# A two-block Flamingo kernel on one core: a fourth weight buffer, GpSimd's sorting queue in another order, and the last sum on GpSimd

**Profiler page.** The page is one execution under the profiler, slowest core; times in us unless marked ns, Lnnn a source line. Parts: engine busy times, 40 slices in busy tenths (PEclk is TensorE's granted clock), DMA queues, the critical chain, the costliest instruction groups (busy, mean ns, idle before and its releaser), DMA issues.

```text
span 437.7 us, 7403 instructions
## 1 busy us (share of the span) xinstructions
PE 320.0 (73%) x2346; PEld 258.7 (59%) x2347; DVE 260.6 (60%) x844; ACT 197.0 (45%) x394; POOL 155.0 (35%) x267
## 2 busy tenths in 40 slices
PE   2398884543578999999999998741489988898900
PEld 1277773103327888878778785531278878787800
DVE  5748885798947879788898886244032221222117
ACT  1146663639325575766656565501143434343300
POOL 4241111803515012131543725667033444344420
PEclk9969995655556899999999999955599999999965
DMA  7335735550100110110111200002556676657245
GB/s 190 134 144 226 309 98 72 76 116 22 36 0 7 36 33 19 28 28 19 45 30 42 54 2 26 22 27 58 158 151 211 169 226 189 206 161 221 90 158 153
DMA packets 30617, 43.75 MB, mean 100 GB/s; under 512 B 5075, under 2 KB 24086, under 8 KB 30198
## 3 DMA queue, kind: packets, MB, share of 16 engines
q1 hardware_dynamic: 25798, 35.71, 28.4%
q0 software_dynamic: 3008, 6.23, 4.5%
q10 hardware_dynamic: 1776, 1.38, 1.0%
HBM read 21.99 MB, written 15.01 MB: 85 GB/s over the span
## 4 chain that ended last, share of the span: by engine, by line
PE 39%; issue 21%; POOL 16%; DVE 14%; DMA 7%; ACT 2%; DVEq 0%; POOLq 0%; SPq 0%
PE bank L1351 35%; POOL y_rows L639 10%; DMA k_all<-k_hi 3%; DVE x L1322 2%; POOL k_all L310 2%; POOL sorted_rows L590 1%; DVE nmax L1129 1%; DMA y_in<-y_rows 1%; DVE xn L876 1%; DMA sorted_rows<-token_row,place 1%; POOL rstd L483 1%; PE bank L1377 1%; POOL x L531 1%; PE bank L1589 1%; DMA x<-in_x 1%
## 5 line engine op out<-in xcount | busy, mean ns | idle before, releaser
L796 ACT ACTIVATE probs<-bank 128x512 f32<-128x512 f32 x128 | 71.0, 596 | 40.1 <-PE bank L1351 39.9
L1129 DVE TENSOR_REDUCE nmax<-bank 128x2 f32<-128x512 f32 x128 | 82.4, 684 | 7.9 <-PE bank L1351 7.1
L811 ACT ACTIVATE hid<-bank,wbuf 128x256 f32<-128x256 f32 x92 | 39.6, 474 | 67.7 <-PE bank L1351 67.7
L639 POOL DMA_INDIRECT y_rows<-yout,to_row x46 | 44.0, 957 | 69.8 <-DVE yout L1311 62.5
L1351 PE MATMUL bank<-q_st,k_quad 128*128 128x256 f32 x256 | 56.0, 309 | 0.7 <-ACT probs L796 0.7
L1351 PE MATMUL bank<-k_quad,q_st 128*128 128x256 f32 x256 | 54.0, 299 | 2.7 <-DVE nmax L1129 1.8
L1351 PE MATMUL bank<-xg_t,wbuf 128*128 128x256 f32 x184 | 47.0, 400 | 11.5 <-DMA wbuf<-in_moe_pack 10.3
L1351 PEld LDWEIGHTS bank<-q_st,k_quad 128*128 128x128 f32 x256 | 38.6, 192 | 14.3 <-ACT probs L796 8.7
L1351 PEld LDWEIGHTS bank<-xg_t,wbuf 128*128 128x128 f32 x184 | 34.2, 196 | 18.3 <-DMA wbuf<-in_moe_pack 12.4
L1351 PE MATMUL bank<-wbuf,hid 128*128 128x128 f32 x368 | 44.7, 275 | 0.0
L1351 PEld LDWEIGHTS bank<-k_quad,q_st 128*128 128x128 f32 x256 | 41.3, 201 | 4.7 <-DVE nmax L1129 2.9
(11 more groups left out here) (224 smaller groups left out, 596.3 us busy)
## 6 DMA issues: line engine op xcount, KB each, us to landing
wbuf<-in_moe_pack SPq DMA_DIRECT2D x23, 578.0 KB, 4.0
sorted_rows<-zeros SPq DMA_DIRECT2D x15, 572.0 KB, 4.2
k_quad<-k_all SPq DMA_DIRECT2D x64, 48.0 KB
xg<-sorted_rows SPq DMA_DIRECT2D x23, 132.0 KB, 3.4
ctx_in<-in_ctx SPq DMA_DIRECT2D x8, 128.0 KB, 2.9
x<-in_x SPq DMA_DIRECT2D x4, 256.0 KB, 5.1
k_all<-k_hi SPq DMA_DIRECT2D x16, 64.0 KB
k_all<-k_lo SPq DMA_DIRECT2D x16, 64.0 KB
```

What stands on the lines that cost most here:

```text
L639: pool.indirect_dma_start(out=y_rows[:, :], out_offset=bass.IndirectOffsetOnAxis(ap=to_row[n % 4][:, i:i + 1], axis=0), in_=yout[n % 3][:, ...
L796: act.activation(probs[quad % 2][:, j, :, :], bank[2 + j % 2][:, :] .rearrange("p (r s) -> p r s", r=2), ACT.Exp, scale=SC1)\
L811: act.activation(hid[n % 2][:, ch, :], bank[ch][:, 0:SLOT], ACT.Gelu, bias=wbuf[n % 3][:, B1P + ch:B1P + ch + 1]).then_inc(sem("gelued"), 1)
L1129: dve.tensor_reduce(nmax[m.par][:, gp, qt, :, j], bank[QUERY_BANKS[u % 3]][:, :].rearrange("p (r s) -> p r s", r=2), AX.X, ALU.max, negate ...
```

**Old kernel.**

| what | value |
|---|---|
| time, median of 3 runs (lowest, highest) | 439.57 us (439.3, 442.41) |
| profiled execution, its own time | 440.16 us |
| its span, first to last instruction | 437.7 us |
| TensorE busy | 320.0 us (73%) |
| VectorE busy | 260.6 us (60%) |
| ScalarE busy | 197.0 us (45%) |
| GpSimd busy | 155.0 us (35%) |
| HBM traffic | 21.99 MB read, 15.01 MB written |

**Task.**

```python
x = x + tanh(g_xattn[0]) * causal_attention(norm(x), ctx)          # one head
x = x + tanh(g_ffn[0])   * quantized_gated_ffn(norm(x))            # 352 hidden
x = x + tanh(g_xattn[1]) * attention_16_heads(norm(x), ctx)
x = x + tanh(g_ffn[1])   * moe(norm(x))

def moe(xf):                                                       # 8 experts, hidden 512
    scores, idx = top_k(xf @ gate_w + gate_b, 2)
    g = softmax(scores)                                            # two shares for each token
    for e in range(8):
        y = gelu(xf @ w1[e] + b1[e]) @ w2[e] + b2[e]
        out += share_of(e)[:, None] * y                            # 0 where e was not chosen
```

**Change tried.** Four things change. There are four weight buffers instead of three, and the first four weight loads are issued before SyncE waits for the sorted rows, which are then loaded four in a row. In GpSimd's loop `choose` of a block comes one turn earlier and stands behind `fourth_norm` and ahead of `sort_rows`; at n = 8 the norm now stands ahead of the scatters. In TensorE's step 8 the gates and ranks go from slot 0 to slot 3. The product of `fourth_norm` is two instructions, one for each copy, and the sorting scatters wait for both. Block 3 of the last sum is done by GpSimd (`add_last`) in place of VectorE.

```diff
+WB = 4
...
-        wbuf = [sb(f"wbuf{i}", [P, PACK], scope=d) for i in range(3)]
+        wbuf = [sb(f"wbuf{i}", [P, PACK], scope=d) for i in range(WB)]
...
-                if n >= 3:
-                    sp.wait_ge(sem("y_ready"), n - 2)
+                if n >= WB:
+                    sp.wait_ge(sem("y_ready"), n - WB + 1)
...
             sp.wait_ge(sem("tiles_set"), 2)
-            load_weights(0)
+            for n in range(WB):
+                load_weights(n)
             for i in range(2):
                 sp.wait_ge(sem(f"rows_sorted{i}"), 64 * (BATCH // 2))
-            for n in range(3):
+            for n in range(4):
                 load_rows(n)
-            for n in range(1, 3):
-                load_weights(n)
-            for n in range(3, NT):
+            for n in range(4, NT):
                 load_rows(n)
                 load_weights(n)
...
-                full = [P, 2, 2, DM]
-                pool.tensor_tensor(rows_b[:, :, :, 0:DM], centred[:, :, :].unsqueeze(2).broadcast_to(full),
-                                   rstd[b.par][:, 0:2].unsqueeze(2).unsqueeze(3).broadcast_to(full), ALU.mult)\
-                    .then_inc(sem("xn4_ready"), 1)
+                for k, ready in ((0, "xn4_ready"), (1, "rows_named")):
+                    pool.tensor_tensor(rows_b[:, :, k, 0:DM], centred[:, :, :],
+                                       rstd[b.par][:, 0:2].unsqueeze(2).broadcast_to(full), ALU.mult)\
+                        .then_inc(sem(ready), 1)
...
-                if n >= 3:
-                    choose(pool, n - 3)
-                if n == BATCH:
-                    sort_rows(n - 3)
-                fourth_norm(Step(0, n - 1, BATCH))
-                if 3 <= n < BATCH:
+                fourth_norm(Step(0, n - 1, BATCH))
+                if 2 <= n < BATCH:
+                    choose(pool, n - 2)
+                if n >= 3:
                     sort_rows(n - 3)
...
+            def add_last():
+
+                k = NBLK - 1
+                pool.wait_ge(sem("v_step"), 14)
+                pool.wait_ge(sem(f"y_landed{k}"), 16)
+                for i in range(BT):
+                    for j in range(2):
+                        yb = y_in[k][:, i, j, :]
+                        ins = pool.tensor_scalar(yb, yb, weight[:, BT * k + i, j:j + 1], 0.0, ALU.mult, ALU.add)
+                ins.then_inc(sem("x_last"), 1)
+                xb = x[:, k * BLK:(k + 1) * BLK].rearrange("p (i d) -> p i d", d=DM)
+                for j in range(2):
+                    pool.wait_ge(sem("x_last"), j + 1)
+                    pool.tensor_tensor(xb, y_in[k][:, :, j, :], xb, ALU.add).then_inc(sem("x_last"), 1)
...
-            for k in range(NBLK):
+            for k in range(NBLK - 1):
                 add_sums(k)
...
-                    if is_step(s, BATCH) and k == 0:
+                    if is_step(s, BATCH) and k == 3:
                         pe.wait_ge(sem("s_maxed"), 16 * BATCH)
```

More of the change, by code:

```diff
@@ L417, in load_weights @@
                 e = sp.value_load(tile_expert[0:1, n:n + 1], min_val=0, max_val=EXPERTS - 1)
-                if n >= 3:
-                    sp.wait_ge(sem("y_ready"), n - 2)
-                sp.dma_start(wbuf[n % 3][:, :], t["moe_pack"][ds(e, 1)].rearrange("o p n -> (o p) n"))\
-                  .then_inc(sem(f"w_landed{n % 3}"), 16)
+                if n >= WB:
+                    sp.wait_ge(sem("y_ready"), n - WB + 1)
+                sp.dma_start(wbuf[n % WB][:, :], t["moe_pack"][ds(e, 1)].rearrange("o p n -> (o p) n"))\
+                  .then_inc(sem(f"w_landed{n % WB}"), 16)
             def load_rows(n):
@@ L450, in _, with store @@
             load_sums(2)
-            for k in range(NBLK):
-                sp.wait_ge(sem("x_final"), 2 * k + 2)
+            def store(k):
                 sp.dma_start(out_tiles[:, BT * k:BT * k + BT, :], x3d[:, BT * k:BT * k + BT, :])\
                   .then_inc(sem("stored"), 16)
+            for k in range(NBLK - 1):
+                sp.wait_ge(sem("x_final"), 2 * k + 2)
+                store(k)
+            sp.wait_ge(sem("x_last"), 3)
+            store(NBLK - 1)
             sp.wait_ge(sem("stored"), 16 * NBLK)
@@ L645, in _ @@
                 scatter(n)
+            def add_last():
[11 more added lines that the diff above has]
+                    pool.tensor_tensor(xb, y_in[k][:, :, j, :], xb, ALU.add).then_inc(sem("x_last"), 1)
+            add_last()
         @block.scalar
@@ L805, in _ @@
             for n in range(NT):
-                act.wait_ge(sem(f"w_landed{n % 3}"), 16 * (n // 3 + 1))
+                act.wait_ge(sem(f"w_landed{n % WB}"), 16 * (n // WB + 1))
                 for ch in range(HC):
@@ L811, in _ @@
                     act.activation(hid[n % 2][:, ch, :], bank[ch][:, 0:SLOT],
-                                   ACT.Gelu, bias=wbuf[n % 3][:, B1P + ch:B1P + ch + 1]).then_inc(sem("gelued"), 1)
+                                   ACT.Gelu, bias=wbuf[n % WB][:, B1P + ch:B1P + ch + 1]).then_inc(sem("gelued"), 1)
             def load_sums(k):
@@ L1307, in weigh @@
                 dve.wait_ge(sem("y_done"), n + 1)
-                dve.wait_ge(sem(f"w_landed{n % 3}"), 16 * (n // 3 + 1))
+                dve.wait_ge(sem(f"w_landed{n % WB}"), 16 * (n // WB + 1))
                 if n >= 3:
@@ L1312, in weigh @@
                                   bank[4 + n % 2][:, 0:SLOT].rearrange("p (i d) -> p i d", d=DM),
-                                  wbuf[n % 3][:, B2P:B2P + DM].unsqueeze(1).broadcast_to([P, 2, DM]), ALU.add)\
+                                  wbuf[n % WB][:, B2P:B2P + DM].unsqueeze(1).broadcast_to([P, 2, DM]), ALU.add)\
                    .then_inc(sem("y_ready"), 1)
@@ L1658, in hidden @@
             def hidden(n):
-                pe.wait_ge(sem(f"w_landed{n % 3}"), 16 * (n // 3 + 1))
+                pe.wait_ge(sem(f"w_landed{n % WB}"), 16 * (n // WB + 1))
                 pe.wait_ge(sem("xg_t_ready"), n + 1)
@@ L1665, in hidden @@
                     mm(bank[ch][:, 0:SLOT],
-                       wbuf[n % 3][:, ch * P:(ch + 1) * P], xg_t[n % 2][:, :]).then_inc(sem("hid_done"), 1)
+                       wbuf[n % WB][:, ch * P:(ch + 1) * P], xg_t[n % 2][:, :]).then_inc(sem("hid_done"), 1)
             def output(n):
@@ L1675, in output @@
                         ins = mm(bank[4 + n % 2][:, i * P:(i + 1) * P], hid[n % 2][:, ch, i * P:(i + 1) * P],
-                                 wbuf[n % 3][:, HID + ch * DM:HID + (ch + 1) * DM], start=(ch == 0), stop=(ch == HC - 1))
+                                 wbuf[n % WB][:, HID + ch * DM:HID + (ch + 1) * DM], start=(ch == 0), stop=(ch == HC - 1))
                 ins.then_inc(sem("y_done"), 1)
```

2 lines of the change are left out of this document (1 added, 1 removed).

**After the run.** The edit saved 1.4% of the run time.

| | before | after |
|---|---|---|
| time, median (lowest to highest), 4 runs each on one chip | 439.44 us (438.21 to 442.41) | 432.93 us (432.08 to 433.69) |
| profiled execution, its span | 440.16 us, 437.72 us | 433.37 us, 431.35 us |
| GpSimd busy | 155.0 us | 162.0 us |

The ratio is 0.986, with a 95% interval of 0.982 to 0.990: faster by 1.4%, at 432.9 us where 429.9 had been predicted, inside the range. To see where the missing 3 us went, the span is cut at five events that stand in both traces, and the stages are compared one by one.

A forecast was written before the change was run, and what follows sets the result against it. Weight-load waits were taken to bound TensorE's expert stage. Terms -11.7 + 2.6 - 1.2 + 0.6 = -9.7 from 440.16 gave 430.5, less 0.6 for the median: 429.9 us, range 426.3 to 434.9, forecast chance 0.62.

The forecast's parts named there:

- The bound, and the four buffers: Expert stage: weight-load waits bound TensorE; a fourth buffer gives loads two tiles of lead and removes the waits, -11.7 us.
- a sign of being wrong: Weight loads: a landing that grows to 7 us or more would show the forecast wrong.
- the 3.84 us a tile: Expert stage: tile spacing without waits, used to place tile 22 19 x 3.84 = 73.0 us after tile 3.
- the transfers carry no more: Rival, expert stage: bandwidth-bound, tiles stay 4.40 us apart, first rows held back +4.7 us; 443.7 us, chance 0.05.
- The last step and the sorting queue: Last attention step: TensorE gains 2.4 us, but twelve scatters queue behind block 7's norm; last lands later, +2.6 us.
- the bounds: Last attention step: TensorE's gain between 1.5 us (clock as before) and 3.4 (next product at full clock too); 2.4 expected.
- weights in front of the rows cost nothing: Sorting: four weight loads take 6.2 us at 375 GB/s, in by about 310, before the rows may be loaded.
- the queue takes back +5.0: Rival, sorting: TensorE gains nothing in the last step and all twelve scatters come on top, 432.3 us; chance 0.12.
- The halves: Attention steps: with the norm product in halves `place` goes between them, 0.3 us in each of four steps, -1.2 us.
- GpSimd adds the last block: Final sums: GpSimd takes block 3, gaining 0.1 us undisturbed, but its products slow beside VectorE's sums, +0.6 us.
- 434.9, where VectorE had finished at 435.0: Final sums: GpSimd starts at 429.3, needs 5.5 us, ends at 434.9; undisturbed gain 0.1 us.
- the tail becomes the bound: Rival, final sums: VectorE and GpSimd take turns from 429.3, the end is at 438.2; 432.5 us, chance 0.17.

The follow-up runs named there:

- experiment 1: The changed kernel with the last block's sum given back to VectorE: 426.98 us against 440.16 for the kernel before, ratio 0.970.
- experiment 4: The kernel before with only the fourth weight buffer and four weight loads ahead of the rows: 427.93 us, ratio 0.973.
- experiment 6: The kernel before with only the norm product split into two instructions: 437.87 us, ratio 0.996.
- experiment 8: The changed kernel with the last sum on VectorE, block 5's scatters ahead of block 7's norm, one weight load ahead of the rows: 422.42 us, ratio 0.962.
- experiments 4 to 7: Besides experiment 4 and experiment 6: order alone in the kernel before, 438.13 us; experiment 1 with block 5's scatters ahead of block 7's norm, 423.76 us.

**Why the prediction was right or wrong.**

**The bound, and the four buffers: right, the size too small** (-11.7 against -13.9). The waits for `wbuf` are gone, nothing took their place, and the landing stayed under the two tiles of time that a load now has: 5.5 us at most in the stage. One of the four loads in front of the rows took 7.3, which the prediction had named as a sign of being wrong, but no tile waited for it. The term that was off is the 3.84 us a tile. It was read between tile 3 and tile 4 in the earlier trace rows, and tile 3 had itself just waited: its products took 1.99 us and tile 4's 1.92, and after the change, where no tile waits, they take 1.89. Such tiles stand 3.73 us apart; 19 tiles x 0.11 us are 2.1 of the 2.2 us. The rival "the transfers carry no more" is out: 231 GB/s from 330 to 390 us, more than the 207 that the prediction had asked for, at a landing of 4.0 us.

**The last step and the sorting queue: the steps right, the landing too short** (+2.6 against +3.6). Turning expected at 281.9, found at 281.87; last scatter expected at 306.1 (307.3 less the 1.2 of the halves), found at 305.99. The 0.13 us that the prediction gave the semaphore stood in no row; the turning began 0.05 us after `av` was there (281.82). The clock came out between the bounds, with one of the two products at full speed, and that is partly luck: with the new order the product with `inv_wide` took 1.16 us in four of seven traces and 1.93 to 1.99 in three, among them that of experiment 1, whose kernel is the same up to there. In the five traces without it, it took 1.67 to 2.08. What failed is the sentence that weights in front of the rows cost nothing: the last scatter landed in 5.22 us and not 4.3, and in experiment 4 it was the row load that paid, 4.02 us for 2.25. The scatter's 0.9 us are most of the missing 1.0. The rival that the queue takes back +5.0 didn't come about.

**The halves: right** (-1.2 expected): `place` took 0.18 us in the median, expected 0.3, and the steps of the blocks took 1.3 us less (experiment 6). The -1.1 of the table is near the forecast by chance: in that trace `av` of block 0, ahead of the first norm product, came 0.5 us later than before, and from there to `av` of block 7 it took 1.6 us less, 0.3 of which appears only together with the new order.

**GpSimd adds the last block: wrong, +0.6 against +5.5.** The step that failed is the comparison "434.9, where VectorE had finished at 435.0". It took the program to be over a fixed time after its last sum, on whichever engine. But GpSimd's drain ends 7.75 us after its last instruction, and moving that instruction from the last scatter to the last sum brings it out from behind VectorE's work. By the records, SyncE's stores had landed 13.1 us after VectorE's first sum (427.20 - 414.14), where it was 11.5 before (437.50 - 426.01): 1.6 us. The other 3.9 us are the drain.

Of the 1.6 us, 0.6 are VectorE's longer sums. The rest lies in the stores: blocks 2 and 3 came due together, their stores were issued at 423.79 and 424.21, and the last landed in 2.8 us, where the median of the four is 2.3.

In the sums the prediction had the loser wrong. GpSimd was hardly slower: its products took 0.395 us in the median, for 0.369, and its sums 1.26 as in the earlier trace rows. The 0.458 us by which the prediction priced the products is the first of its six, beside a VectorE instruction with one tile of input; here too only the first took so long, 0.49. VectorE paid. The durations of its sums, from the same view of its line before (first fence) and after:

```profile
L1322 DVE SCALAR_TENSOR_TENSOR x<-y_in,weight,x x32: 346/347/352, 426.0 to 434.7; 128x128 f32<-128x128 f32 x32
```

```profile
L1342 DVE SCALAR_TENSOR_TENSOR x<-y_in,weight,x x24: 340/351/1427, 414.1 to 423.4; 128x128 f32<-128x128 f32 x24
```

By the records, the two sums of VectorE beside GpSimd's sums took 1.427 and 1.416 us, so each waited for a whole sum of 1.26, and ended 0.15 us behind it. Beside GpSimd's products VectorE's sums took 0.451 us and began 0.375 us apart, where they begin 0.263 apart by themselves. The 24 sums took 9.63 us and not the 6.74 that 24/32 of 8.99 would be. Thus VectorE gave up a quarter of its sums and finished them 0.6 us later than it would have finished all of them. The Trainium skill, "SBUF — State Buffer", section "Who interferes with whom", says that the engine that comes first has the shared port for a whole instruction and the other blocks fully. The trace agrees with the whole instruction beside GpSimd's two sums; on who came first it doesn't, as far as records tell, since those of VectorE's two sums begin 0.02 and 0.01 us ahead of GpSimd's. Beside the products there was one sum of VectorE for each product, and each sum ended 0.14 us behind a product, so there too the two may have taken turns; no run here tells that from a mere slowing.

The rival "the tail becomes the bound" gave 432.5 us, close to the result, but for another reason: in it GpSimd waited for VectorE, and the last sum would have ended 12.2 us after VectorE's first (438.2 - 426.01). It was the other way round, the last sum ended after 9.6 us, and most of the cost was the drain, which no rival had. The pauses between VectorE's sums that the prediction held against this rival are not in the records, where each sum begins before the last has ended, but for 0.03 us between groups.

**The sum.** The terms give -1.1 + 3.6 - 13.9 - 0.5 + 5.5 = -6.4 us in the span, and another 0.4 lies outside it (433.37 - 431.35 against 440.16 - 437.72). Predicted were -9.7. The tail's error of 4.9 us was partly made up by the 2.2 us of the expert stage. That the result came near the forecast, through two errors of opposite sign, is luck. The -0.5 ahead of the first sum (a load of 4.79 us and not 5.16) has no cause that a run here shows.

**What stays open.** The four parts by themselves measured -2.7%, -0.2%, -0.4% and +0.9%, together -2.4%, and the change -1.4%. With intervals of some 0.4 to 0.6% each this is at the edge of what the measurement can hold together; the interaction of the order with the four loads (1.0 to 1.5 us more than their sum in the table of experiment 8) is the one part of it that rows show, and the clock of the last step, which differs between traces of the same code, is in these numbers. What GpSimd's drain does in its 7.75 us was not tried.

**What to carry to other kernels.**

Before work goes to another engine near the end, read which engine's last record closes the program: in these kernels GpSimd's last instruction had to end some 8 us ahead of the program, or its drain added to the time, and a window in which nothing at all is busy is how it shows. Read a unit's time (here a tile's) where neither it nor the one before it has waited. When loads are issued earlier to shorten a later stage, look at what stands on the critical path in the transfers at that moment, and put ahead of it only the one that is needed first.

**What the hardware showed that was not expected.**

- GpSimd's closing DRAIN ended 7.75 to 7.77 us after its last instruction, whether that was an indirect scatter, a sum of 1.26 us or a memset of 0.1 us, in the eight traces above and in those of experiments 4 to 7. In the kernel before VectorE's and TensorE's ended 0.05 us after their last instruction and ScalarE's 0.19; SyncE's took 0.007.
- VectorE's sum with two SBUF tiles waited for a whole GpSimd sum (1.42 us beside 1.26), but took only 0.451 us, for 0.347, beside a stream of GpSimd's one-input products, one sum to a product.
- The last sorting scatter, of 128 rows, landed in 2.27 us where the only weight load had been issued 5.1 us ahead, in 3.85 to 4.35 us in seven traces with one issued up to 0.3 us ahead, and in 4.3 to 5.2 in four traces with four of them. The first row load landed in 2.2 to 2.3 us, or, where the four loads had begun only just ahead of the last scatter, in 4.0 to 4.1.
